# Attention loop's operations in another order: steps in pairs, two buffers of transposed probabilities, one middle slot

## What was changed

There are two buffers of transposed probabilities, so an attend may come one step later. On every engine the operations of a pass stand in another order; TensorE's list does two steps' scores, two attends and, in part, two transposes behind each other, splits the output projection and some transposes in two, and does three projections and the row transposes of the next block at the end of the pass. Banks of PSUM are assigned anew, and the experts' weights pass through one slot. TensorE's list is given whole; the lists of the other engines are rearranged in the same way.

```diff
-            probsT = sb("probsT", [P, 2, ST, S], stack=a)
+            probsT = [sb(f"probsT{i}", [P, 2, ST, S], stack=a) for i in range(2)]
...
-            middle_slots = [sb(f"middle_slot{i}", [P, PIECE], stack=a)[:, :] for i in range(2)]
+            middle_slot = sb("middle_slot", [P, PIECE], stack=a)[:, :]
...
-        ORDER = (0, 3, 2, 8, 6, 9, 10, 11, 1, 7, 4, 5)
+        ORDER = (2, 6, 7, 0, 1, 3, 8, 9, 10, 11, 4, 5)
...
             def probsT_out(b, u):
                 act.wait_ge(pt_done, 2 * (STEPS * b + u) + 1)
-                wait(act, av_done, STEPS * b + u)
-                act.copy(flat(probsT[:, 0, :, :]), p_pt[:, 0, :]).then_inc(pt_out_a, 1)
+                wait(act, av_done, STEPS * b + u - 1)
+                act.copy(flat(probsT[u % 2][:, 0, :, :]), p_pt[:, 0, :]).then_inc(pt_out_a, 1)
...
             def scores(b, u):
                 p, d = u // 2, u % 2
                 if u == 0:
-                    pe.wait_ge(proj_lo, LOWS * b + nth_low(6))
+                    pe.wait_ge(proj_lo, LOWS * b + nth_low(1))
                 elif u == 1:
                     pe.wait_ge(proj_lo, LOWS * b + nth_low(8))
-                elif u == 3:
-                    pe.wait_ge(proj_lo, LOWS * (b + 1))
                 elif u == 4:
                     pe.wait_ge(proj_out, PROJS * (b + 1))
                 else:
                     pe.wait_ge(exp_done, 4 * (STEPS * b + u - 1))
...
+            def probs_half(b, u, h):
+                if h == 0 and u == 0:
+                    pe.wait_ge(proj_lo, LOWS * b + nth_low(9))
+                elif h == 0 and u == 2:
+                    pe.wait_ge(proj_out, PROJS * b + nth(11))
+                elif h == 0:
+                    pe.wait_ge(pt_out_a, STEPS * b + u)
+                else:
+                    wait(pe, pt_out_b, STEPS * b + u)
+                pe.wait_ge(normed_p, 4 * (STEPS * b + u) + 2 * h + 2)
+                for k in range(ST):
+                    for t in range(ST):
+                        mm = pe.transpose(p_pt[:, h, k * S + t * P:k * S + (t + 1) * P],
+                                          probs[u % 2][:, h, t, k * P:(k + 1) * P], ident[:, :])
+                mm.then_inc(pt_done, 1)
+
+            def probs_t(b, u):
                 for h in range(2):
+                    probs_half(b, u, h)
...
+            OUT_PARTS = ([(0, 0), (0, 1), (0, 2)], [(0, 3), (1, 0), (1, 1), (1, 2), (1, 3)])
...
             def iteration(b, nxt, cur, prev, old):
                 pb = b - 1
                 if cur:
                     project(b, 0)
                 if prev:
+                    probs_t(pb, 6)
+                if cur:
+                    project(b, 1)
+                if old:
+                    places(b - 2, cur)
+                if cur:
+                    project(b, 3)
+                    project(b, 8)
+                if prev:
+                    if cur:
+                        pe.wait_ge(proj_lo, LOWS * b + nth_low(7))
+                    else:
+                        pe.wait_ge(attn_out, PAIRS * b - 2)
+                    attend(pb, 4)
                     attend(pb, 5)
-                    probs_t(pb, 6)
-                if cur:
-                    project(b, 3)
-                    rows_t(b)
-                if old:
-                    places(b - 2)
-                if cur:
-                    project(b, 2)
-                if prev:
-                    probs_t(pb, 7)
-                if cur:
-                    project(b, 8)
-                    project(b, 6)
-                if prev:
-                    attend(pb, 6, cur)
-                if cur:
+                if cur:
+                    scores(b, 0)
                     scores(b, 1)
-                    scores(b, 0)
-                if prev:
+                if prev:
+                    probs_half(pb, 7, 0)
+                    out_project(pb, 0, old)
+                    probs_half(pb, 7, 1)
+                if cur:
+                    project(b, 9)
+                if prev:
+                    attend(pb, 6)
                     attend(pb, 7)
-                    out_project(pb, cur)
-                if cur:
-                    project(b, 9)
+                if cur:
+                    scores(b, 3)
+                    scores(b, 2)
+                    probs_t(b, 0)
+                if prev:
+                    out_project(pb, 1)
+                if cur:
+                    probs_t(b, 1)
                     project(b, 10)
                     project(b, 11)
-                    scores(b, 2)
-                    probs_t(b, 0)
-                    project(b, 1)
-                    project(b, 7)
-                if prev:
-                    moe_rows_t(pb, cur)
-                if cur:
                     project(b, 4)
                     project(b, 5)
-                    scores(b, 3)
-                    attend(b, 0)
-                    probs_t(b, 1, prev)
-                    scores(b, 4)
-                    attend(b, 1)
-                    probs_t(b, 2)
                 if nxt:
                     context_t(b + 1)
                 if cur:
+                    probs_half(b, 2, 0)
+                    attend(b, 0)
+                    attend(b, 1)
+                    scores(b, 4)
                     scores(b, 5)
+                    probs_half(b, 2, 1)
+                if prev:
+                    moe_rows_t(pb, cur)
+                if cur:
+                    probs_t(b, 3)
+                if nxt:
+                    project(b + 1, 2)
+                    rows_t(b + 1)
+                if prev:
+                    logits(pb, cur)
+                if cur:
+                    if prev:
+                        pe.wait_ge(moeT_lo, b)
+                    else:
+                        pe.wait_ge(attn_out, PAIRS * b + 1)
                     attend(b, 2)
-                    probs_t(b, 3)
+                    attend(b, 3)
                     scores(b, 6)
-                    attend(b, 3)
+                    scores(b, 7)
+                    if nxt:
+                        pe.wait_ge(rowsT_lo, 2 * b + 4)
+                    if prev:
+                        pe.wait_ge(router_step, ROUTER_STEPS * pb + 1)
                     probs_t(b, 4)
-                if prev:
-                    logits(pb, nxt)
-                if cur:
-                    scores(b, 7)
-                    attend(b, 4)
+                if nxt:
+                    project(b + 1, 6)
+                    project(b + 1, 7)
+                if cur:
                     probs_t(b, 5)
 
             stage_a(pe, iteration)
```

More of the change, by code:

```diff
@@ L216, in xattn_moe_kernel @@
         early_in = [sem(f"early_in{i}") for i in range(4)]
-        middle_in = [sem(f"middle_in{i}") for i in range(2)]
+        middle_in = sem("middle_in")
         late_in = [sem(f"late_in{i}") for i in range(LATE_SLOTS)]
@@ L258, in xattn_moe_kernel @@
         y_dram = y_rows[0:DUMP, :].rearrange("(b t p k) d -> b p t k d", t=ST, p=P, k=TOP_K)
-        early_slots = [flat(t) for t in (probs[0][:, :, :, :], probs[1][:, :, :, :], probsT[:, :, :, :], attnT[:, :, :])]
+        early_slots = [flat(t) for t in (probs[0][:, :, :, :], probs[1][:, :, :, :], probsT[0][:, :, :, :], attnT[:, :, :])]
         def gate_up_source(e, slot):
@@ L404, in _ @@
                     sp.wait_ge(early_lo, n - 3)
-                load_piece(early, n, early_in)
+                load_piece(early, n, early_in[n % 4])
             sp.dma_start(wout[:, :, :], Wout.rearrange("(c p) n -> p c n", p=P)).then_inc(wout_in, 16)
-            for n in range(2):
-                load_piece(middle, n, middle_in)
+            load_piece(middle, 0, middle_in)
             def iteration(b, load, store):
@@ L422, in _ @@
             iteration(0, True, False)
-            for n in range(2, MIDDLE):
-                sp.wait_ge(middle_hi, n - 1)
+            for n in range(1, MIDDLE):
+                sp.wait_ge(middle_hi, n)
                 load_piece(middle, n, middle_in)
@@ L537, in iteration @@
                     wait_alone(pool, copies_set, b - 1)
-                    for i in range(ST * TOP_K):
+                    for i in range(6):
                         send(i)
@@ L541, in iteration @@
                     normalise(b, 0)
-                if prev:
-                    rsqrt(norm2(b, cur))
+                    normalise(b, 1)
+                if old:
+                    for i in range(6, ST * TOP_K):
+                        send(i)
                 if cur:
@@ L548, in iteration @@
                                        ALU.add).then_inc(x_res_set, 1)
-                    for u in range(1, STEPS - 1):
+                if prev:
+                    rsqrt(norm2(b, cur))
+                if cur:
+                    normalise(b, 2)
+                    normalise(b, 3)
+                if nxt:
+                    rsqrt(norm1(b + 1))
+                if cur:
+                    for u in range(4, STEPS - 1):
                         normalise(b, u)
```

(185 more changed lines are left out.)

139 lines of the change are left out of this document (53 added, 86 removed).

## The program it belongs to

```python
def attention(x, context):           # x is layer-normed; 8 heads of 64
    sim1 = einsum('bhid,bhjd->bhij', q2, k1) * SCALE
    out1 = einsum('bhij,bhjd->bhid', softmax(sim1), v1)
    sim2 = einsum('bhid,bhjd->bhij', q1, k2) * SCALE
    out2 = einsum('bhij,bhjd->bhid', softmax(sim2), v2)
    out = out1 * alpha + out2 * (1 - alpha)
    return out @ Wout + bout
...
x = x + attention(layernorm(x), ctx)
x = x + moe(layernorm(x))            # router, top 4 of 16, GLU experts, combine
```

## The kernel as it stood

| | before |
|---|---|
| time, median of 3 runs | 2122.01 us (2120.58 to 2124.7) |
| the profiled execution's own time | 2123.98 us |
| span of its trace | 2122.2 us |
| PE, weight load, DVE, ACT, POOL busy | 90%, 77%, 67%, 59%, 57% |
| PE's share of the chain that ended last | 83% |

### Its profile

One profiled execution on the slowest core, in us unless ns is written; L12 is line 12 of the kernel. 1 busy time (PEld: TensorE's weight loads), 2 busy tenths in 40 slices (PEclk: granted clock), 3 DMA queues, 4 the chain that ended last, 5 costly groups with the idle time before them and its releaser, 6 DMA issues.

```text
span 2122.2 us, 52602 instructions
## 1 busy us (share of the span) xinstructions
PE 1906.7 (90%) x15778; PEld 1642.2 (77%) x15779; DVE 1414.0 (67%) x3205; ACT 1259.6 (59%) x3605; POOL 1210.4 (57%) x1683
## 2 busy tenths in 40 slices
PE   5999999999999999999999999999729999999600
PEld 4788888888888888888888888888529999999600
DVE  4566666666766666676666666667546666666598
ACT  4766666667666666766666676666415655655400
POOL 2466666656666665666666566566526666666500
PEclk9999999999999999999999999999859999999855
DMA  4611111111111111111111111111288765665599
GB/s 142 165 37 35 35 46 49 45 35 35 35 40 45 50 40 35 35 35 40 45 50 40 35 35 35 40 41 49 83 201 249 225 181 178 186 181 178 188 412 360
DMA packets 158599, 210.56 MB, mean 99 GB/s; under 512 B 24273, under 2 KB 131425, under 8 KB 158562
## 3 DMA queue, kind: packets, MB, share of 16 engines
q1 hardware_dynamic: 119394, 127.75, 20.1%
q0 software_dynamic: 26112, 71.86, 9.3%
q10 hardware_dynamic: 13056, 10.50, 1.7%
HBM read 113.02 MB, written 97.03 MB: 99 GB/s over the span
## 4 chain that ended last, share of the span: by engine, by line
PE 83%; DVE 6%; DMA 3%; issue 3%; SPq 2%; POOL 2%; ACT 1%; POOLq 0%; DVEq 0%; ACTq 0%
PE p_s L1051 12%; PE p_av L1149 12%; PE p_pt L1133 12%; PE p_s L1115 10%; PE p_gu L1304 9%; PE p_x L1184 5%; PE p_s L1061 4%; PE p_y L1322 4%; DVE z_ahead L1021 4%; PE p_xt L1293 2%; PE p_x L1051 2%; PE p_pt L1051 2%; PE p_av L1061 2%; PE p_pt L1061 2%; PE p_at L1314 1%
## 5 line engine op out<-in xcount | busy, mean ns | idle before, releaser
L527 POOL TENSOR_TENSOR probs<-probs,inv 128x256 f32<-128x256 f32 x1024 | 595.4, 612 | 435.2 <-DVE inv L853 434.5
L618 ACT ACTIVATE probs<-p_s,nmx 128x256 f32<-128x256 f32 x1024 | 474.5, 487 | 68.2 <-DVE nmx L846 63.5
L846 DVE TENSOR_REDUCE nmx<-p_s 128x4 f32<-128x1024 f32 x256 | 313.0, 1223 | 142.4 <-PE p_s L1115 138.6
L559 POOL DMA_INDIRECT y_rows<-y_out,xg x288 | 276.1, 959 | 175.9 <-issue 109.1
L519 POOL DMA_INDIRECT x_rows<-routed,slot_i x256 | 252.2, 985 | 169.8 <-DVE target L838 95.6
L1133 PEld LDWEIGHTS p_pt<-ident,probs 128*128 128x128 f32 x2048 | 222.0, 141 | 87.3 <-issue 62.2
L1133 PE MATMUL p_pt<-ident,probs 128*128 128x128 f32 x2048 | 279.9, 280 | 7.3 <-issue 4.8
L1149 PE MATMUL p_av<-probsT,val 128*64 128x256 f32 x2048 | 280.1, 394 | 6.0 <-DVE probsT L750 5.3
L750 DVE COPY probsT<-p_pt 128x512 f32<-128x512 f32 x256 | 175.9, 687 | 109.8 <-PE p_pt L1133 107.1
L1051 PE MATMUL p_s<-rowsT_hi,wp_hi 128*128 128x256 f32 x768 | 231.6, 302 | 8.3 <-DVE wp_lo L866 8.3
L606 ACT COPY probsT<-p_pt 128x512 f32<-128x512 f32 x256 | 152.3, 595 | 137.7 <-PE p_pt L1133 117.5
(11 more groups left out here) (184 smaller groups left out, 4710.2 us busy)
## 6 DMA issues: line engine op xcount, KB each, us to landing
xg<-x_rows SPq DMA_DIRECT2D x144, 257.0 KB, 3.4
y_in<-y_rows SPq DMA_DIRECT2D x32, 1024.0 KB, 8.4
rows<-in_ctx_dram SPq DMA_DIRECT2D x32, 256.0 KB, 2.6
x_in<-in_x_dram SPq DMA_DIRECT2D x32, 256.0 KB, 2.6
mid_rows<-x_mid SPq DMA_DIRECT2D x32, 256.0 KB, 2.2
z_ahead<-mid_rows SPq DMA_DIRECT2D x24, 256.0 KB
out_dram<-z_ahead ACTq DMA_DIRECT2D x24, 256.0 KB, 8.6
y_rows<-y_out,xg POOLq DMA_INDIRECT x288
```

The source lines that it names most:

```text
L527: pool.tensor_tensor(pr[:, h, t, :], pr[:, h, t, :], rc[:, g:g + 1].to_broadcast([P, S]), ALU.mult).then_inc(normed_p, 1)
L559: pool.indirect_dma_start(y_rows, bass.IndirectOffsetOnAxis(ap=xg[r][:, i, D:D + 1].bitcast(I32), axis=0), y_out[r % 4][:, i, :], None).th ...
L618: act.activation(probs[u % 2][:, h, t, :], p_s[:, 2 * (u % 2) + h, t * S:(t + 1) * S], ACT.Exp, bias=nmx[u % 2][:, g:g + 1], accum_out=sum ...
L846: dve.tensor_reduce(nmx[i][:, :], p_s[:, 2 * i:2 * i + 2, :].rearrange("p h (t k) -> p (h t) k", t=ST), AX.X, ALU.max, negate=True).then_i ...
```

## On the chip

The kernel now needs 1.5% less time.

| | before | after |
|---|---|---|
| time, median | 2124.79 us (8 runs, 2120.58 to 2127.2) | 2091.93 us (7 runs, 2086.98 to 2095.05) |
| ratio to before | | 0.9845, 95% interval 0.9831 to 0.9858 |
| span of the trace | 2122.2 us | 2090.0 us |
| PE, weight load, DVE, ACT, POOL busy | 90%, 77%, 67%, 59%, 57% | 89%, 79%, 68%, 60%, 58% |

A forecast was written before the change was run, and what follows sets the result against it. The prediction took TensorE's own time in a pass to bound the kernel: 2122 us, less 56 for fewer changes of kind, plus 16 for new waits (12) and the single slot (4), gives 2082 us, range 2055 to 2122.

The forecast's parts named there:

- What bounds the loop: Attention loop: TensorE is busy nearly every microsecond of a 46.2 us pass, so only its own time counts.
- The gain, the main cause: TensorE's order in a pass: fewer changes between attends, transposes and scores save 1.8 us a pass, 56 us over 31 passes.
- The discount: Weight loader's idle time at changes of kind: 1.8 of 2.57 us a pass counted, part being hidden behind running matmuls.
- the 0.52 us that fewer changes to scores were to bring: Weight loader's idle time before scores: they follow another kind four times a pass instead of six, saving 0.52 us.
- New waits in the pass: Scores' banks, released only after row maximum and two rounds of exponentials, 5.0 us: 0.4 us a pass allowed, 12 us.
- The single slot: First pass: the experts' weights coming through one slot were to cost 4 us.
- The strongest other way: Evacuations delay exponentials, TensorE waits for both pairs' banks: 2.5 us a pass, 78 us, ending at 2144 us; slower 0.16.

## Review

### Why the prediction was right

The forecast was 2082 us in a range of 2055 to 2122, faster; 2091.93 us were measured. The step that carried it holds. Two terms were mis-sized, one each way, and that they nearly cancel is luck.

- **What bounds the loop: right.** It said that TensorE has no waits to lose and that only its own time in a pass counts. Before the change TensorE is busy 1198.6 of the 1200 us from 200 us on, and behind it 1198.8. Giving the old order the second buffer and the relaxed waits alone left a pass at 46.22 us.
- **The gain, the main cause: right in kind and size.** It said that fewer changes between attends, transposes and scores save 1.8 us a pass, 56 us over 31 passes. A pass fell from 46.22 to 44.53 us, by 1.69; over the 29 passes that can be marked, 49.6 us. With the pairs of attends and scores broken up again, and nothing else undone, a pass took 46.28 us and the kernel 2145.15 us: without the pairs the pass's gain is gone (0.15 us of that pass is waiting for exponentials). That attends run faster behind each other the forecast said from lines that show only single ones; the changed kernel shows it, with 1.88 us for two in place of 2 x 1.02. In a pass the shape on which TensorE's array is run changes 12 times instead of 23, and with the pairs broken up 20 times. The Trainium skill, TensorEngine Tiling (Array Packing), section Key Properties, states that a change of tiling mode drains TensorE. The trace agrees, without showing the drain itself: attends run as 128 x 64, scores as 64 x 128, transposes and projections as 128 x 128, and before the change the same eight transposes took 1.02 us to the next start with an attend ahead and scores behind, 0.85 us with an attend ahead and a projection behind, and 0.79 us between two projections, where the shape does not change.
- **The discount: right in its sum, by luck in its parts.** The idle time of the weight loader that was to go came to 2.57 us a pass, and 1.8 was counted since part of it hides behind running matmuls. In all, that idle time fell by 2.5 us a pass (116.2 us in 26 passes to 53.1 in 27) and the pass by 1.69. But the 0.52 us that fewer changes to scores were to bring did not show: idle time before scores stayed at 41 us, since it is 0.16 or 0.17 us a time behind transposes and 0.38 behind an attend, and all scores stand behind attends now. Idle time before transposes fell by more than was counted, since 20.9 us of it stood in a row that named GpSimd as what was waited for, which the forecast did not count.
- **New waits in the pass: sized too high.** It allowed 0.4 us a pass, 12 us, for exponentials that release the banks late. Hardly any came: in 1200 us of the changed loop TensorE waits 1.2 us in all, for GpSimd. In the timeline of one pass a pair's two rounds of exponentials end at 820.4 us, and TensorE comes to the scores that need the banks only at 821.23.
- **The single slot: sized far too low.** It put 4 us on it. With a second slot given back the changed kernel took 2072.71 us, so the slot costs 19 us, 18.4 of them in the first 140 us; the old order with one slot (and two buffers) is 22 us slower than before. The term priced the transfers. It left out that ScalarE waits for nine of the twelve pieces, 16.7 us in all, ahead of exponentials in its list, that the next block's rows queue behind the last piece, and that TensorE's granted clock was lower behind such waits: 14.4 us are idle time of TensorE, and in 4.0 us the same matmuls take longer, at a mean granted clock of 0.91 of 2.4 GHz instead of 0.96. Without this, the kernel would have been 52 us faster than before instead of 33.
- **The strongest other way did not come about:** 2144 us, by 2.5 us a pass of waiting for exponentials.

The sum was 40 us to the good, and the spans of the two traces differ by 32. The marked passes brought 49.6 us instead of 56 and had none of the 12 us of waits; what lies ahead of them took 14.0 us more instead of 4 (18.4 us of the slot, less 4.5 by which the changed kernel with two slots is ahead of the old one there), and what lies behind them 3.5 us more, which the forecast did not have. No run was made on those 3.5 us, and they stay open; kernels with equal code there already differ by about 2 us (656.2 us behind the last mark in the changed kernel, 654.0 with the second slot given back). Too much for waits by 12 us and too little for the slot by 15 us almost cancel, so the forecast lies nearer to the measured time than its terms do.

### What to carry to other kernels

When the matrix engine is full, look at the order of its operations: two of a shape behind each other nearly halved the number of changes here (23 to 12 in a pass), and a change cost 0.13 to 0.20 us. The weight loader's idle time in which it waits for nothing shows where the changes are, and was more than the gain here (2.5 us less of it for a pass that fell by 1.69). A buffer that is given up for such an order is priced by what stands in line behind it, on the engine that empties it and in the queue that fills it, not by its own traffic.

### What was not expected of the hardware

The price of a change depends on what stands on both sides. Timeline of TensorE before the change, eight transposes (L1133) ahead of a projection (L1051), first behind an attend and then behind another projection:

```profile
814.36 1.09 PE L1133 MATMUL p_pt<-ident,probs 128*128 128x128 f32 x8
815.21 0.36 PE L1051 MATMUL p_s<-rowsT_hi,wp_hi 128*128 128x256 f32 x1
...
822.27 1.04 PE L1133 MATMUL p_pt<-ident,probs 128*128 128x128 f32 x8
823.06 0.36 PE L1051 MATMUL p_s<-rowsT_hi,wp_hi 128*128 128x256 f32 x1
```
